# Early expert outputs added around the last routing, split gate logits, and an idle TensorE product per step late in the last batch

## What was changed

The adds of early steps 0 and 1 are issued before and after the last batch's routing on GpSimd, instead of after it; those of steps 2, 3 and 4 and the gathers of steps 5, 6 and 7 are ordered anew, with step 7's tokens gathered between the adds of steps 3 and 4. Step 5 of the later steps no longer gathers tokens. The gate logits of a batch (job Lp) are computed in two halves, two tiles at the end of attention's step 9 and two in the middle of step 10. In the last batch, each of steps 10 to 15 issues one more product (ident by wo_sb, 512 columns) into a PSUM bank that is no longer used.

```diff
@@ -80,6 +80,7 @@
 
 PUT_STEPS = [14, 2, 6, 10]
 PUT_SLOTS = [(0, 2), (0, 3), (1, 1), (1, 2)]
+KEEP_FROM = STEPS - 2 * LEAD
 FIRST, MID, LAST, TAIL = range(4)
 
 
@@ -532,6 +533,12 @@
                                  Ks[rows, q, 2 * g + hh // 2, kt * P:(kt + 1) * P].bitcast(F32R),
                                  Qs[rows, q, 2 * g + hh // 2, :].bitcast(F32R), start=True, stop=True).then_inc(st_mm, 1)
 
+            def keep_busy(j):
+
+                if j == KEEP_FROM:
+                    pe.wait_ge(max_rd, 4 * NP * NB)
+                nc.tensor.matmul(psMax[:, 0, :], ident[:, :], wo_sb[:, :, :], start=True, stop=True)
+
             def values(b, j, q):
 
                 g, kt = j // QT, j % QT
@@ -543,9 +550,10 @@
                                             probs[:, j % 2, hh, :], start=(kt == 0), stop=(kt == QT - 1))
                 last.then_inc(pv_mm, 1)
 
-            def job(b, kind, name, q, n=None):
+            def job(b, kind, name, q, n=None, tiles=range(QT)):
                 n = number(b, kind, name) if n is None else n
-                wait(pe, job_rd, n)
+                if 0 in tiles:
+                    wait(pe, job_rd, n)
                 context = cT[:, 1 - q, :, :]
                 what = name[0]
                 if what == "T":
@@ -599,7 +607,7 @@
                     for i in range(QT):
                         last = nc.tensor.transpose(psM[:, i * P:(i + 1) * P], h2[:, i, k * P:(k + 1) * P], ident[:, :])
                 elif what == "L":
-                    for qt in range(QT):
+                    for qt in tiles:
                         for k in range(KD):
                             last = nc.tensor.matmul(psM[:, qt * E:(qt + 1) * E], h2T[:, k, qt * P:(qt + 1) * P],
                                                     wg_sb[:, k, :], start=(k == 0), stop=(k == KD - 1))
@@ -608,7 +616,8 @@
                     n = 2 * QT * E
                     nc.tensor.matmul(psM[:, 0:n], upper[:, :], choice[:, :, :, :], start=True, stop=True)
                     last = nc.tensor.matmul(psM[:, n:2 * n], ones[:, :], choice[:, :, :, :], start=True, stop=True)
-                last.then_inc(job_mm, 1)
+                if QT - 1 in tiles:
+                    last.then_inc(job_mm, 1)
 
             pe.wait_ge(setup, 1)
             pe.wait_ge(wload, 16 * 6)
@@ -643,8 +652,12 @@
                         values(b, j - 1, q)
                     elif kind != FIRST:
                         values(b - 1, STEPS - 1, 1 - q)
+                    if j > 0 and "Lp" in JOBS[j - 1][1] and "Lp" in names:
+                        job(b, kind, "Lp", q, None, range(2, QT))
                     for name in amid:
                         job(b, kind, name, q)
+                    if j >= KEEP_FROM and kind == LAST:
+                        keep_busy(j)
                     scores_t(b, kind, j, 2, q)
                     if ahead:
                         scores_max(pb, pair % NP, qt + 1, 1, pq)
@@ -652,7 +665,7 @@
                     if ahead:
                         scores_max(pb, pair % NP, qt + 1, 0, pq)
                     for name in after:
-                        job(b, kind, name, q)
+                        job(b, kind, name, q, None, range(2) if name == "Lp" else range(QT))
             pe.wait_ge(b1_done, 1)
             batches(pe, body)
             values(NB - 1, STEPS - 1, 1)
@@ -1562,15 +1575,32 @@
                 for s in range(RING):
                     early_tokens(s)
 
+            def add_outputs(s, u, c, tokens):
+
+                pool.wait_ge(y_done, 2 * s + c + 1)
+                pool.sem_inc(pool_step, 1)
+                g.indirect_dma_start(out_rows, bass.IndirectOffsetOnAxis(ap=tokens.bitcast(U32), axis=0),
+                                     y[:, u, c, :], None, compute_op=ALU.add, bounds_check=NTOK - 1,
+                                     oob_is_err=False).then_inc(added, 16)
+
+            def early_add(s):
+
+                wait(pool, added, 32 * s)
+                for c in range(2):
+                    add_outputs(s, s % RING, c, early_meta[:, s, c, 2:3])
+
+            out_rows = out.rearrange("b t d -> (b t) d")
+
             batches(pool, body)
             inverse_root(mv2, r2, ln2_stat, ln2_rs, NB)
             keep(NB)
             pool.wait_ge(x_tr, 1)
             pool.sem_inc(pool_step, 1)
             early_tokens(4)
+            early_add(0)
             routes(NB, TAIL)
             scatter(NB)
-
+            early_add(1)
 
             def gather_meta(s, u, c):
 
@@ -1591,40 +1621,25 @@
                     g.indirect_dma_start(X[:, u, c, :], None, h2d[:, :], bass.IndirectOffsetOnAxis(
                         ap=meta_in[:, v, c, 2:3].bitcast(U32), axis=0)).then_inc(g_x[u], 16)
 
-            def add_outputs(s, u, c, tokens):
-
-                pool.wait_ge(y_done, 2 * s + c + 1)
-                pool.sem_inc(pool_step, 1)
-                g.indirect_dma_start(out_rows, bass.IndirectOffsetOnAxis(ap=tokens.bitcast(U32), axis=0),
-                                     y[:, u, c, :], None, compute_op=ALU.add, bounds_check=NTOK - 1,
-                                     oob_is_err=False).then_inc(added, 16)
-
-            def early_add(s):
-
-                wait(pool, added, 32 * s)
-                for c in range(2):
-                    add_outputs(s, s % RING, c, early_meta[:, s, c, 2:3])
-
-            out_rows = out.rearrange("b t d -> (b t) d")
-
             pool.wait_ge(tiles_done, 1)
             pool.wait_ge(scat, 16 * 2 * QT * NB)
             pool.wait_ge(x1_st, 32 * NB)
             for c in range(2):
                 gather_meta(5, 1, c)
-            for c in range(2):
-                gather_meta(6, 2, c)
+            gather_meta(6, 2, 0)
             gather_tokens(5, 1, 1)
-            early_add(0)
+            gather_meta(6, 2, 1)
+            early_add(2)
             gather_tokens(6, 2, 1)
             for c in range(2):
                 gather_meta(7, 3, c)
-            for s in range(1, EARLY):
-                early_add(s)
+            early_add(3)
+            gather_tokens(7, 3, 1)
+            early_add(4)
 
             def expert_step(s, u, r):
 
-                if not isinstance(s, int) or s + 2 < SUPER:
+                if not isinstance(s, int) or EARLY < s < SUPER - 2:
                     gather_tokens(s + 2, (u + 2) % RING, r + (u + 2) // RING)
                 pool.wait_ge(added, 32 * s)
                 if not isinstance(s, int) or s + 3 < SUPER:
```

## The program it belongs to

```python
x = x + attention(layernorm(x), ctx, mask, Wq, Wk, Wv, Wo)      # 16 heads, softmax over 512 keys
h = layernorm(x)                                                # 4096 tokens x 256
gates = softmax(h @ Wg)                                         # 8 experts
idx1, idx2 = best and second best expert of each token; w1, w2 = their gates over their sum
pos = place of a token in its expert's list, in order of tokens (a list keeps at most C = 2048)
h1 = gelu(xe @ W1[e] + b1[e])                                   # 256 -> 1024 for each expert
ye = h1 @ W2[e] + b2[e]                                         # 1024 -> 256
out = x + w1 * ye[idx1, pos1] + w2 * ye[idx2, pos2]
```

## Where the time went without the edit

| | |
|---|---|
| time before, median of 3 runs | 1206.79 us (1206.42 to 1214.86) |
| profiled execution, its own time | 1209.45 us |
| its span | 1207.9 us |
| TensorE (PE) busy | 1064.5 us, 88% |
| VectorE (DVE) busy | 762.9 us, 63% |
| ScalarE (ACT) busy | 767.5 us, 64% |
| GpSimd (POOL) busy | 574.2 us, 48% |
| mean granted clock of TensorE | 0.92 of full |

### One profiled run, no edit

How to read it: one execution, slowest core, us unless ns; L and a number is a source line. 1 busy time by engine, 2 the same in 40 slices (tenths; PEclk the granted TensorE clock), 3 DMA queues, 4 the chain that set the end, 5 groups by cost and what they waited for, 6 DMA issues and landing times.

```text
span 1207.9 us, 23275 instructions
## 1 busy us (share of the span) xinstructions
PE 1064.5 (88%) x7072; PEld 735.8 (61%) x7073; DVE 762.9 (63%) x1465; ACT 767.5 (64%) x1481; POOL 574.2 (48%) x709
## 2 busy tenths in 40 slices
PE   3288899999998999999888888849999999999996
PEld 1133344344443434434333488849999999999996
DVE  2176677777776777777755267525666665666663
ACT  2047867768776776777757555526767667676763
POOL 5104132342623526235245444656776777676652
PEclk9769999998998989989878599979999999999998
DMA  7829195491953918629116844666545432132310
GB/s 207 105 51 151 65 127 174 73 176 54 132 169 67 183 56 121 180 48 182 54 51 239 321 149 106 175 162 170 131 118 131 119 69 38 38 48 39 50 26 1
DMA packets 66009, 137.60 MB, mean 114 GB/s; under 512 B 13220, under 2 KB 31596, under 8 KB 64356
## 3 DMA queue, kind: packets, MB, share of 16 engines
q1 hardware_dynamic: 36900, 81.27, 32.8%
q0 software_dynamic: 28880, 54.23, 17.7%
q10 hardware_dynamic: 144, 1.05, 0.2%
HBM read 75.70 MB, written 37.28 MB: 94 GB/s over the span
## 4 chain that ended last, share of the span: by engine, by line
PE 63%; DVE 10%; issue 7%; ACT 7%; DMA 6%; POOL 4%; DVEq 1%; POOLq 0%; SPq 0%; ACTq 0%
PE psT L711 15%; PE psMax L694 15%; PE psO L542 8%; PE psT L531 7%; PE psM L563 5%; DVE negmax L964 4%; ACT probs L773 3%; PE psMax L517 2%; PE psM L593 2%; PE psM L577 2%; DMA Qs<-zrows 2%; DMA out<-y,early_meta 2%; ACT Qs L813 2%; PE psM L569 1%; PE psO L680 1%
## 5 line engine op out<-in xcount | busy, mean ns | idle before, releaser
L964 DVE TENSOR_REDUCE negmax<-psMax 128x2 f32<-128x1024 f32 x256 | 310.1, 1222 | 114.3 <-PE psMax L517 112.9
L773 ACT ACTIVATE probs<-psT 128x512 f32<-128x512 f32 x512 | 286.7, 600 | 80.5 <-PE psT L531 75.9
L531 PE MATMUL psT<-Qs,Ks 51*128 51x512 f32 x512 | 217.0, 495 | 37.1 <-ACT probs L773 24.1
L694 PE MATMUL psMax<-XT,W1cur 128*128 128x256 f32 x1872 | 234.6, 284 | 2.2 <-DVE W1cur L1294 2.2
L711 PE MATMUL psT<-Ws,hT 128*128 (+1 forms) x1872 | 233.3, 284 | 1.1 <-DVE hT L1302 1.1
L517 PE MATMUL psMax<-Ks,Qs 51*128 51x512 f32 x512 | 211.6, 499 | 23.2 <-DMA Qs<-zrows 18.4
L694 PEld LDWEIGHTS psMax<-XT,W1cur 128*128 128x128 f32 x1872 | 229.8, 190 | 2.6 <-DVE XT L1282 2.5
L890 ACT ACTIVATE hg<-psMax,bcur 128x256 f32<-128x256 f32 x312 | 130.8, 471 | 156.3 <-PE psMax L694 149.5
L711 PEld LDWEIGHTS psT<-Ws,hT 128*128 128x128 f32 x1872 | 226.2, 191 | 1.5 <-DVE hT L1302 1.0
L1302 DVE TENSOR_TENSOR hT<-hg,hT 128x512 fp32r<-128x512 f32 x156 | 104.6, 690 | 137.0 <-ACT hT L883 137.0
L531 PEld LDWEIGHTS psT<-Qs,Ks 51*128 51x128 f32 x512 | 87.4, 200 | 168.8 <-ACT probs L773 115.4
(11 more groups left out here) (199 smaller groups left out, 1102.0 us busy)
## 6 DMA issues: line engine op xcount, KB each, us to landing
wparts<-wsplit POOLq DMA_DIRECT2D x16, 1024.0 KB, 5.5
Ws<-wparts SPq DMA_DIRECT2D x32, 512.0 KB, 4.0
Ws<-wparts SPq DMA_DIRECT2D x10, 1024.0 KB, 11.4
raw<-W POOLq DMA_DIRECT2D x16, 512.0 KB, 7.2
Qs<-Qhi SPq DMA_DIRECT2D x32, 256.0 KB
Ks<-Khi SPq DMA_DIRECT2D x32, 256.0 KB
Wraw<-W SPq DMA_DIRECT2D x16, 512.0 KB, 3.3
Wraw<-W SPq DMA_DIRECT2D x5, 1024.0 KB, 5.6
```

Of the source, the lines that this page charges most:

```text
L531: nc.tensor.matmul(psT[:, hh % 2, :], Ks[rows, q, 2 * g + hh // 2, kt * P:(kt + 1) * P].bitcast(F32R), Qs[rows, q, 2 * g + hh // 2, :].bit ...
L694: last = nc.tensor.matmul(psMax[:, f // 2, half], W1cur[:, w, k, f * P:(f + 1) * P].bitcast(F32R), XT[:, a, k, :].bitcast(F32R), start=(k ...
L773: nc.scalar.activation(probs[:, j % 2, hh, :], psT[:, hh % 2, :], ACT.Exp, scale=SCALE).then_inc(exp_rd, 1)
L964: v.tensor_reduce(both[:, :, QT * (pair % 2) + qt], psMax[:, 2 * (qt % 2):2 * (qt % 2) + 2, :], AX, ALU.max, negate=True).then_inc(max_rd, 1)
```

## Expected

Where the change acts, GpSimd was taken to bound the kernel, issuing gathers and adds in order. The chain's 16 us was the only term counted: 1206.8 - 16 = 1190.8; predicted 1190.5 us, between 1184 and 1198.

## Timing with the edit

The edit saved 1.0% of the run time.

| | before | after |
|---|---|---|
| median, 8 runs each | 1206.99 us (1204.34 to 1214.86) | 1196.86 us (1190.3 to 1200.85) |
| ratio | | 0.9896, 95% interval 0.9859 to 0.9934 |
| profiled execution, its own time | 1209.45 us | 1191.07 us |
| its span | 1207.9 us | 1189.6 us |
| GpSimd's first table gather (tiles' tables ready) to the end | 454.65 us | 440.81 us |

The kernel became faster by about 1%: 10 us by the medians, 12.6 us by the means, from which the ratio comes (1209.03 and 1196.47 us). Single executions of the same kernel lie up to 16 us apart (1200.88 to 1216.87 in 19 runs of before that were taken beside the first experiments), so the 18.3 us between the two profiled spans is not the change's size; stretches inside the traces are compared instead.

A forecast was written before the change was run, and what follows sets the result against it.

The forecast's parts named there:

- the chain's term: GpSimd's adds of steps 0 and 1 move into idle time; the chain, with step 7's gather inside, moves by about 16 us.
- The 2 us taken off for step 7's gather: On GpSimd, step 7's gather now stands inside the chain of adds, so 18.05 us off the chain becomes about 16 us.
- Step 5's gather one place earlier: On GpSimd, step 5's token gather goes out one meta gather earlier, worth about 2 us.
- The idle products: On TensorE in late attention: if they hold the clock up, attention ends 2 to 4 us earlier; counted as nothing.
- the case that the clock falls: In late attention, six idle products cost about 10 us if the clock falls anyway, some 4 us absorbed by a wait.
- The gate logits in halves: They move work within a TensorE-bound step of attention: worth nothing.

The follow-up runs named there:

- whole change, first and second profile: The whole change against the kernel before: first timing 0.9896 (eight runs each); timed once more, on the chip of the run without idle products, 0.9882 (six runs).

## Looking back

### Why the prediction was right in its cause and too high in its gain

**The main cause.** The gain comes from the shorter chain of adds on GpSimd: each step's adds of expert outputs wait until those of the step before have landed, and later gathers of tokens stand behind them in GpSimd's order. With the adds and gathers reordered and TensorE's program left as it was (GpSimd's part alone), the kernel took 0.9831 of the time before (0.9782 to 0.9880; 0.9876 by plain means), with TensorE's part alone (gate logits in halves and idle products) 0.9993 (0.9962 to 1.0023). With only step 7's gather of tokens moved ahead of the adds of steps 2 to 4 it took 0.9979 (0.9934 to 1.0023), and TensorE's wait of 16 us at step 7 went to step 8 (17.50 us). With the adds moved and that gather left behind them it took 0.9862 (0.9804 to 0.9919). The prediction named this mechanism: two adds leave the chain for idle time, and the wait at step 7 goes. The trace after shows no wait there, where there were 16.14 us, and 5.44 us of new waits at steps 8, 10 and 11. No run moved one of the two adds alone.

**The step that failed is the size of the chain's term.** The prediction took 16 us: 18.05 us, the distance from step 0's add to step 2's add, less about 2 us for step 7's gather. Measured, the chain from the first table gather to step 5's add fell from 58.40 to 44.59 us, that is by 13.81 us. The 18.05 us held more than two adds. Step 0's add was followed by the token gathers of step 6 and the table gathers of step 7, which had no other place; it was 11.06 us from that add to the next. That work now follows step 2's add, so from step 2's add to step 3's it is 10.85 us, where it was 8.02 us: 2.83 us of the 18.05 stayed. Step 5's add follows step 4's after 13.45 us instead of 11.75 us, 1.70 us more, of which 1.42 us is the table gathers of step 8 in between (5.63 us from the first of them to the add, instead of 4.21). The other two distances changed by +0.34 and -0.63 us. 18.05 - 2.83 - 1.70 - 0.34 + 0.63 = 13.81.

The 2 us taken off for step 7's gather did not show. From step 3's add to step 4's it took 8.20 us with the gather in between and 8.83 us without it, because GpSimd has to wait there until step 3's adds have landed (2.10 us with the gather, 5.38 us without). So 16 us came within 2.2 us of the measured 13.81 us partly by luck: one deduction that was not due stood for another, 4.24 us in sum, that was left out.

**About 12 us reach the end.** Over all eight profiles, the stretch from the first table gather to step 5's add took 44.35 us in the mean of the five with the adds moved, against 59.10 us in the other three, 14.7 us less. Behind step 5's add, some of it was lost again: from there to the end it took 398.6 us in the mean of the five, against 395.8 us (in the pair of before and after 396.2 us both). Time from GpSimd's first table gather to the end of the span, in one profiled execution of each kernel:

| kernel | us |
|---|---|
| before | 454.65 |
| TensorE's part alone | 454.37 |
| only step 7's gather moved | 455.78 |
| whole change, first and second profile | 440.81, 445.28 |
| GpSimd's part alone | 444.66 |
| adds moved, step 7's gather behind them | 443.82 |
| whole change without idle products | 440.20 |

The mean of the five with the adds moved is 442.95 us, of the other three 454.93 us: 11.98 us, which agrees with 12.6 us by the means of the timed runs (10.1 us by their medians). The predicted 1190.5 us was 6 us below the measured 1196.86 us, within its range of 1184 to 1198. Whether the kernel is faster by over 1%, to which the prediction gave 0.77, stays open: the interval runs from 0.7% to 1.4%.

**Step 5's gather one place earlier** was put at 2 us and left out of the sum. Its issue did come 2 us sooner after the first table gather (7.28 us instead of 9.23), but TensorE's transposes of step 5 began 13.30 us after it, and 13.42 us before. Over all profiles it is 12.5 us in the mean of the five with this order and 13.4 us in the other three, so leaving the 2 us out was nearer the truth than counting them.

**The idle products.** The prediction said that if they held the clock, attention would end 2 to 4 us earlier, and gave that nothing because GpSimd's scatter decides when the last norm starts. The second half held, the first did not show. The clock was held (1.00 from 650 to 670, where the kernel before had 0.81 and 0.70, and 0.50 behind that), but the six products took 7.4 us in that trace. From the values products of attention's step 9 to those of step 15 it took 29.5, 29.7 and 28.1 us in three profiles with them, and 28.4, 26.8, 25.0, 29.0 and 31.2 us in five without. And whatever TensorE does there, GpSimd's inverse root for the last norm followed 64.1 to 67.6 us after the one in the last batch, in all eight profiles: between them lie GpSimd's own weight split, gathers, routing and scatter. With the idle products taken out of the change the ratio was 0.9885 beside 0.9882. For the case that the clock falls, the prediction's price does not add up: six products at its 2 us are 12 us, not about 10, and no row gives the 4 us of them that a wait was to absorb (TensorE waited 0.28 us there in the trace before). That case did not occur.

**The gate logits in halves** were given nothing, and with them and the products, but GpSimd's part left out, the kernel took 0.9993 of the time before. They were not timed apart from the products.

### What to carry to other kernels

Where one engine issues dependent transfers in order, measure what a removed transfer takes out of the chain from one landmark ahead of it to one behind it, and take off the work between that has nowhere else to go: here 18.05 us between two adds were worth 13.8. Moving a wait's own gather forward only hands the wait to the next step if the chain behind stays as long. Before work is added to keep an engine's clock up, look whether another engine decides when its next input comes: here, in two kernels timed side by side, neither a full nor a half clock over six steps changed the end.

### What was not expected of the hardware

**Reaching a wait early cost time behind the wait.** After attention TensorE waits at L608 (L600 before) for VectorE's normed tokens of the last batch, which it transposes. From there to GpSimd's first gather of table rows it took 46.2 to 46.4 us in the three profiles where that wait was 0.3 us, 48.1 to 48.8 us in the three where it was 4.4 to 5.4 us, and 51.1 us in the two where it was 7.9 us (with GpSimd's part alone, and with only step 7's gather moved; neither has idle products). The granted clock shows where the time goes: windows of the kernel with GpSimd's part alone, where TensorE had 1.60 us of work from 700 to 710, and then of the whole change without idle products, where it had 9.06 us.

```profile
690.00:700.00 10.00, 9.71 (x73) 9.02 (x72) 5.25 (x15) 4.53 (x9) 6.89 (x13) 1.00 0.01 1
700.00:710.00 10.00, 1.60 (x7) 1.23 (x8) 3.80 (x9) 0.59 (x1) 6.75 (x8) 0.75 0.93 257
710.00:720.00 10.00, 10.00 (x48) 10.00 (x47) 2.37 (x7) 3.72 (x6) 5.70 (x4) 0.50 0.80 217
```

```profile
700.00:710.00 10.00, 9.06 (x76) 8.64 (x75) 5.34 (x13) 6.12 (x11) 7.52 (x6) 1.00 0.86 283
710.00:720.00 10.00, 7.51 (x59) 6.88 (x58) 8.01 (x30) 5.61 (x13) 0.45 (x1) 1.00 0.57 192
```

With the wait, the clock stood at 0.50, the lower of its two levels (1.2 GHz), from 710 to 720, on the gate logits that all later routing hangs on; without it, at 1.00 (2.4 GHz). From the first of the transposes to the end of the gate logits it took 8.65 us with the wait and 5.08 us without, 3.57 us of the 4.80 us by which the two stretches differ. The Trainium skill, "TensorE: Matmul & The Clock Gate", section "Part 1: The HAM clock gate", says that the throttled state is the default and activity releases it; these windows agree.

**The adds land late.** In the trace after, GpSimd had issued step 4's second add at 783.67 (782.09 + 1.58 us) and waited 4.08 us until step 4's two adds had landed:

```profile
782.09 1.58 POOL L1582 DMA_INDIRECT out<-y,early_meta  x1 [0.30 <-issue]
...
787.75 0.64 POOL L1608 COPY rowidx<-rows_i 128x1 int32<-128x1 int32 x1 [4.08 <-DMA out<-y,early_meta]
```

The Trainium skill, "DMA: Bandwidth & Descriptors", section "Anatomy of one DMA — SWDGE (gpsimd) path", puts a transfer at about 2.0 us plus its bytes over 436 GB/s, mostly latency of completion; for 128 KB that gives an estimate of 2.3 us. These indirect adds take longer than that, and the measurement decides: of the 13.45 us from step 4's add to step 5's, some 4 us are landing.
